# Cumulative sums spread by a broadcast transfer instead of by TensorE products, in a four-stage layer kernel

### What is the reference?

```python
# 128 heads of 64, 8 groups, state 128, chunk L = 128
dA = jnp.swapaxes(dtc, 2, 3) * A[None, None, :, None]
cs = jnp.cumsum(dA, axis=-1)
seg = cs[..., :, None] - cs[..., None, :]
Lmat = jnp.where(tri, jnp.exp(seg), 0.0)
xdt = xc * dtc[..., None]
scores = jnp.einsum('bclhn,bcshn->bchls', Cc, Bc) * Lmat
Ydiag = jnp.einsum('bchls,bcshp->bclhp', scores, xdt)
...
yg = y * jax.nn.silu(gate)
out = (yg_g * rstd).reshape(Bsz, S, INTER) * norm_w
return out @ out_proj_w.T
```

### What was edited?

The cumulative sums of the core's own tokens, 128 heads by 128 tokens, are stored once in DRAM. For each half a transfer of SyncE's queue reads the 8 rows of that half, 4 KB, and writes them to all 128 partitions, 512 KB, straight into a decay buffer; there are three such buffers now, two before. ScalarE makes all eight falls, in place, and one exponential over the eight heads. The three bf16 parts, their lines and the picking products go, as do VectorE's falls. In each round GpSimd makes the hi cast of the first of the two gate tiles, which ScalarE made before. `lora_left` moves into the part of SBUF that is given up after the second sublayer.

```diff
             loads.append((max(freed, first) if key[0] == "bc" else freed, at[key[:2]], key))
+    for j in range(3, HALVES):
+        loads.append((at["x", 2 * j - 1], at["x", 2 * j - 1] + 1, ("rows", j, 0)))
     return [key for _, _, key in sorted(loads)]
...
 
-        lora_left = sb("lora_left", [P, (KT + B_TILES) * LR])
-        a2_raw = lora_left[:, KT * LR:].rearrange("p (n r) -> p n r", r=LR)[:, :, 0:RANK]
         bca, bcs = sb("bc_conv", [P, N + P]), sb("bc_silu", [P, 2, N + P])
...
         dts, cs = (sb(n, [P, N]) for n in ("dts", "cs"))
-        cs_rest = dtz[:, 0:P]
-        cs_parts = dta.bitcast(BF16)[:, 0:CPARTS * P].rearrange("p (i t) -> p i t", i=CPARTS)
-        cs_lines = sb("cs_lines", [CPARTS * CB, D], BF16)
-        pick = sb("pick", [CPARTS * CB, CB], BF16)
+        cs_out = nc.dram_tensor("cs_out", (HEADS, P), F32, kind="Internal").ap()
         past_w = sb("past_w", [P, P])
         past_t, dt_t, cs_t, ecs_t = (sb(n, [P, HEADS]) for n in ("past_t", "dt_t", "cs_t", "ecs_t"))
         G = sb("cb", [P, 2, N])
 
-        E = (sb("decay", [P, HPH, P]), hid[:, :, :].rearrange("p a (b c) -> p (a b) c", b=2))
+        E = (sb("decay", [P, HPH, P]), sb("decay_too", [P, HPH, P]), hid[:, :, :].rearrange("p a (b c) -> p (a b) c", b=2))
         xps, xdt, xD = (sb(n, [P, 2, HC]) for n in ("x_past", "x_dt", "x_skip"))
...
                 lora_a = early.enter_context(nc.sbuf_tensor("lora_a", [P, KT, 3, LR], F32))
+                lora_left = early.enter_context(nc.sbuf_tensor("lora_left", [P, (KT + B_TILES) * LR], F32))
+                a2_raw = lora_left[:, KT * LR:].rearrange("p (n r) -> p n r", r=LR)[:, :, 0:RANK]
             q13, q2 = (layer.enter_context(nc.sbuf_tensor(n, shape, FP8)) for n, shape in (
...
             sp.dma_start(x[:, :, :], dram["x0"]).then_inc(S.x_in, 16)
+            def rows_load(j):
+
+                if j >= 3:
+                    sp.wait_ge(S.y_mm, 2 * j - 4)
+                sp.dma_start(E[j % 3][:, :, :].rearrange("p h t -> p (h t)"),
+                             cs_out[HPH * j:HPH * (j + 1), :].rearrange("h t -> (h t)").unsqueeze(0).broadcast_to([P, HPH * P]))\
+                  .then_inc(rows_in[j % 3], 16)
+
             for i, (name, n, _) in enumerate(load_order(order)):
+                if name == "rows":
+                    rows_load(n)
+                    continue
                 _, came, size = ring_of(name)
                 last = nth[name, n] - size
                 if i == 1:
                     sp.wait_ge(S.x_in, 16)
                 if (name, n) == ("x", 5):
-                    sp.wait_ge(S.cs_part, 2 * CPARTS - 1)
-                    for part in range(CPARTS):
-                        sp.dma_start(cs_lines[CB * part:CB * (part + 1), :].rearrange("g (h t) -> g h t", t=P),
-                                     cs_parts[:, part, :]).then_inc(S.cs_lined, 16)
+                    sp.wait_ge(S.dt_v, 5)
+                    sp.dma_start(cs_out, cs[:, OWN]).then_inc(S.cs_stored, 16)
+                    sp.wait_ge(S.cs_stored, 16)
+                    for j in range(3):
+                        rows_load(j)
                 if last >= 0:
...
                  .then_inc(S.split_lo, 1)
+
+            def high(k):
+
+                n = split_order[k]
+                wait_split(g, k)
+                g.wait_ge(S.split_hi, k)
+                g.tensor_copy(split_tile(w_hi, *n), wtile(*n)).then_inc(S.split_hi, 1)
 
...
             for q in range(HALVES + 1):
+                if q:
+                    high(split_beside(q)[0])
                 for k in split_beside(q):
...
             v.wait_ge(S.ident_in, 16)
-            for i in range(CPARTS):
-                rows = slice(CB * i, CB * (i + 1))
-                v.tensor_copy(pick[rows, :], ident[rows, rows]).then_inc(S.pick_set, 1)
             tay_split(0)
...
 
-            def cs_split():
-
-                rest = cs[:, OWN]
-                for i in range(CPARTS):
-                    if i:
-                        v.wait_ge(S.cs_part, 2 * i - 1)
-                        v.tensor_tensor(cs_rest, rest, cs_parts[:, i - 1, :], ALU.subtract).then_inc(S.cs_part, 1)
-                        rest = cs_rest
-                        v.wait_ge(S.cs_part, 2 * i)
-                    else:
-                        v.wait_ge(S.dt_v, 5)
-                    v.tensor_copy(cs_parts[:, i, :], rest).then_inc(S.cs_part, 1)
-
             def dt_past():
...
 
-            def seg(j):
-                v.wait_ge(S.cs_mm, 2 * j + 2)
-                for h in range(HPH // 2):
-                    ins = v.tensor_scalar(E[j % 2][:, h, :], bank[6][:, P * h:P * (h + 1)],
-                                          cs_t[:, HPH * j + h:HPH * j + h + 1], 0.0, ALU.subtract, ALU.min)
-                ins.then_inc(S.seg_done, 1)
-
             def x_tokens(j):
+                if j >= 2:
+                    v.wait_ge(S.y_inside, j - 1)
                 v.wait_ge(S.turn_mm, 2 * j + 2)
...
             def decays(j):
-                v.wait_ge(S.exp_done, 2 * j + 2)
+                v.wait_ge(S.exp_done, j + 1)
                 v.wait_ge(S.cb_done, 2 * (j // 2) + 2)
-                v.tensor_tensor(E[j % 2][:, :, :], E[j % 2][:, :, :], G[:, (j // 2) % 2, P:N].unsqueeze(1).broadcast_to([P, HPH, P]),
+                v.tensor_tensor(E[j % 3][:, :, :], E[j % 3][:, :, :], G[:, (j // 2) % 2, P:N].unsqueeze(1).broadcast_to([P, HPH, P]),
                                 ALU.mult).then_inc(S.m_done, 1)
...
                 if 1 <= q <= HALVES:
-                    seg(q - 1)
                     x_tokens(q - 1)
                 if q < HALVES:
                     x_conv(q, 0)
                 if q == 0:
                     dt_chain()
-                    cs_split()
                     dt_past()
...
                     a.wait_ge(S.dt_v, 6)
-                    a.wait_ge(S.cs_lined, 16 * CPARTS)
                 elif i == S13:
...
 
-                a.wait_ge(S.cs_mm, 2 * j + 2)
-                if j >= 2:
-                    a.wait_ge(S.y_mm, 2 * j - 2)
-                for h in range(HPH // 2, HPH):
-                    ins = a.activation(E[j % 2][:, h, :], bank[7][:, P * (h - HPH // 2):P * (h - HPH // 2 + 1)], ACT.Relu,
+                a.wait_ge(rows_in[j % 3], 16 * (j // 3 + 1))
+                for h in range(HPH):
+                    ins = a.activation(E[j % 3][:, h, :], E[j % 3][:, h, :], ACT.Relu,
                                        scale=-1.0, bias=cs_t[:, HPH * j + h:HPH * j + h + 1])
                 ins.then_inc(S.falls_done, 1)
 
             def decay_exp(j):
-                a.wait_ge(S.seg_done, j + 1)
-                half = HPH // 2
-                a.activation(E[j % 2][:, 0:half, :], E[j % 2][:, 0:half, :], ACT.Exp).then_inc(S.exp_done, 1)
                 a.wait_ge(S.falls_done, j + 1)
-                a.activation(E[j % 2][:, half:, :], E[j % 2][:, half:, :], ACT.Exp, scale=-1.0).then_inc(S.exp_done, 1)
+                a.activation(E[j % 3][:, :, :], E[j % 3][:, :, :], ACT.Exp, scale=-1.0).then_inc(S.exp_done, 1)
 
...
                     falls(q - 1)
-                for k in gates:
-                    high(k)
+                if gates:
+                    a.wait_ge(S.split_hi, gates[1])
+                    high(gates[1])
                 if q == 0:
...
 
-            def cs_rows(j):
-
-                if j >= 2:
-                    pe.wait_ge(S.y_inside, j - 1)
-                elif j:
-                    pe.wait_ge(S.seg_done, 1)
-                    pe.wait_ge(S.falls_done, 1)
-                if j == 0:
-                    pe.wait_ge(S.pick_set, CPARTS)
-                    pe.wait_ge(S.cs_lined, 16 * CPARTS)
-                for i in range(2):
-                    r = 2 * j + i
-                    pe.matmul(bank[6 + i][:, :], pick[:, r:r + 1].broadcast_to([CPARTS * CB, P]), cs_lines[:, :],
-                              start=True, stop=True).then_inc(S.cs_mm, 1)
-
             def turn_half(j):
...
                 g = (j // 2) % 2
-                pe.wait_ge(S.seg_done, min(j + 2, HALVES))
-                pe.wait_ge(S.falls_done, min(j + 2, HALVES))
-                if j == HALVES - 1:
+                if j:
                     pe.wait_ge(S.y_inside, j)
                 pe.wait_ge(S.xps_done, j + 1)
                 pe.matmul(bank[6][:, :], G[:, g, 0:P], xps[:, j % 2, :], start=True, stop=True).then_inc(S.y_mm, 1)
                 pe.wait_ge(S.m_done, j + 1)
                 for h in range(HPH):
                     c = slice(HEAD_DIM * h, HEAD_DIM * (h + 1))
-                    mm = pe.matmul(bank[7][:, c], E[j % 2][:, h, :], xdt[:, j % 2, c], start=True, stop=True)
+                    mm = pe.matmul(bank[7][:, c], E[j % 3][:, h, :], xdt[:, j % 2, c], start=True, stop=True)
                 mm.then_inc(S.y_mm, 1)
...
                         pe.wait_ge(S.dt_t_done, 3)
-                    cs_rows(q - 1)
                     turn_half(q - 1)
```

More of the change, by code:

```diff
@@ L51 @@
 GC = INTER // GROUPS
-CB, CPARTS = 32, 3
 CPAST = 4
```

(3 more changed lines are left out.)

### What did one profiled run look like?

The page is one execution under the profiler, slowest core; times in us unless marked ns, Lnnn a source line. Parts: engine busy times, 40 slices in busy tenths (PEclk is TensorE's granted clock), DMA queues, the critical chain, the costliest instruction groups (busy, mean ns, idle before and its releaser), DMA issues.

```text
span 493.5 us, 8017 instructions; the slowest of 8 cores (477.8 to 493.5 us)
## 1 busy us (share of the span) xinstructions
PE 462.8 (94%) x2873; PEld 383.1 (78%) x2873; DVE 377.0 (76%) x689; ACT 347.1 (70%) x579; POOL 251.0 (51%) x143
## 2 busy tenths in 40 slices
PE   8989998999979999999999999989999989898894
PEld 7978756999779899988779779758788777563783
DVE  3577676757689869679869679768889899775595
ACT  1345755433467999999988997896876996749453
POOL 0010050000012669788978796685867884864180
PEclk9999999999999999999999999998999999899998
DMA  7788993999964485876888989879676786447000
GB/s 200 220 252 258 265 226 69 247 260 258 289 231 142 135 248 170 259 207 206 203 277 239 265 268 271 181 234 285 137 260 189 230 306 213 142 152 262 0 1 23
DMA packets 32679, 102.15 MB, mean 207 GB/s; under 512 B 3600, under 2 KB 3728, under 8 KB 32608
## 3 DMA queue, kind: packets, MB, share of 16 engines
q1 hardware_dynamic: 21168, 75.08, 47.4%
q10 hardware_dynamic: 11296, 25.89, 22.2%
q0 software_dynamic: 176, 0.67, 0.7%
HBM read 101.27 MB, written 0.26 MB: 206 GB/s over the span
## 4 chain that ended last, share of the span: by engine, by line
PE 33%; DVE 22%; ACT 17%; DMA 17%; issue 6%; POOL 4%; ACTq 1%; DVEq 0%; POOLq 0%
DMA raw_ring<-w_x 8%; PE bank L1456 6%; DMA raw_ring<-w_B 5%; ACT w_hi L912 5%; PE bank L83 5%; PE bank L85 5%; PE bank L84 5%; DVE w_lo L513 3%; DVE x_conv_and_silu L703 3%; POOL w_lo L415 3%; PE bank L1436 2%; PE bank L1329 2%; DVE ternary L653 2%; PE bank L1249 2%; ACT stream L936 2%
## 5 line engine op out<-in xcount | busy, mean ns | idle before, releaser
L415 POOL TENSOR_TENSOR w_lo<-raw_ring,w_hi 128x1024 fp32r<-128x1024 f32 x62 | 157.1, 2554 | 136.3 <-DVE w_hi L497 78.1
L83 PE MATMUL bank<-x_turned_hi,w_hi 128*128 128x256 f32 x436 | 125.5, 288 | 3.4 <-DVE x_turned_lo L557 1.8
L84 PE MATMUL bank<-x_turned_lo,w_hi 128*128 128x256 f32 x436 | 123.3, 283 | 0.0
L85 PE MATMUL bank<-x_turned_hi,w_lo 128*128 128x256 f32 x436 | 123.1, 282 | 0.0
L912 ACT ACTIVATE w_hi<-raw_ring 128x1024 fp32r<-128x1024 f32 x75 | 77.3, 1050 | 22.4 <-DMA raw_ring<-w_x 15.1
L703 DVE SCALAR_TENSOR_TENSOR x_conv_and_silu<-bank,par,x_conv_and_silu 128x255 f32<-128x255 f32 (+2 forms) x192 | 77.4, 471 | 17.4 <-ACT x_conv_and_silu L1049 17.2
L83 PEld LDWEIGHTS bank<-x_turned_hi,w_hi 128*128 128x128 f32 x436 | 83.3, 191 | 7.3 <-DVE x_turned_lo L557 2.6
L84 PEld LDWEIGHTS bank<-x_turned_lo,w_hi 128*128 128x128 f32 x436 | 83.4, 191 | 1.0 <-issue 0.2
L85 PEld LDWEIGHTS bank<-x_turned_hi,w_lo 128*128 128x128 f32 x436 | 83.4, 191 | 0.0
L1456 PE MATMUL bank<-whole_ring,y_turned 128*128 128x512 f32 x128 | 58.9, 605 | 0.7 <-DMA whole_ring<-w_out 0.7
L653 DVE SCALAR_TENSOR_TENSOR ternary<-stream,thr,above 128x1024 fp8e4<-128x1024 f32 x24 | 38.9, 1643 | 24.1 <-ACT above L950 24.0
(11 more groups left out here) (189 smaller groups left out, 963.0 us busy)
## 6 DMA issues: line engine op xcount, KB each, us to landing
stream<-w_D ACTq DMA_DIRECT2D x48, 512.0 KB, 6.6
raw_ring<-w_x SPq DMA_DIRECT2D x32, 512.0 KB, 5.2
raw_ring<-w_gate SPq DMA_DIRECT2D x32, 512.0 KB, 7.3
whole_ring<-w_out SPq DMA_DIRECT2D x32, 512.0 KB, 7.8
raw_ring<-w_B SPq DMA_DIRECT2D x17, 512.0 KB, 7.8
raw_ring<-w_A SPq DMA_DIRECT2D x15, 512.0 KB, 5.9
whole_ring<-w_bc SPq DMA_DIRECT2D x8, 512.0 KB, 8.1
whole_ring<-w_fuse SPq DMA_DIRECT2D x4, 512.0 KB, 7.3
```

The source lines that it names most:

```text
L83: pe.matmul(out, lh, rh, start=start, stop=False)
L84: pe.matmul(out, lh, rl, start=False, stop=False)
L85: return pe.matmul(out, ll, rh, start=False, stop=stop)
L415: g.tensor_tensor(split_tile(w_lo, *n), wtile(*n), f32(split_tile(w_hi, *n)), ALU.subtract)\
```

### What were the times without the change?

| what | value |
|---|---|
| time, median of 3 runs | 498.56 us (493.66 to 499.38) |
| the profiled execution | 495.4 us; its slowest core's span is 493.5 us |
| TensorE busy (PE) | 462.8 us, 94% |
| VectorE (DVE) | 377.0 us, 76% |
| ScalarE (ACT) | 347.1 us, 70% |
| GpSimd (POOL) | 251.0 us, 51% |
| moved by DMA | 102.15 MB, 207 GB/s on average |
| chain that ended last | PE 33%, DVE 22%, ACT 17%, DMA 17%, issue 6%, POOL 4% |

### Did it help?

New time over old: 1.068, so slower.

The changed kernel took 530.0 us (median of 4 runs, 528.36 to 531.59), against 496.18 us for the kernel before beside it (4 runs): a ratio of 1.068, 95% interval [1.059, 1.077], some 34 us slower. Executions in which the cores of one die were over 1% longer at a lower granted clock are left out: one of five with the cast back on ScalarE, one of two with the cast alone, whose time is therefore that of a single execution without an interval, and one of the kernel before.

What follows compares the result with a forecast made beforehand. The prediction took TensorE, then VectorE near 400 us, to bound the scan. From 498.6 us it took 9 us for their lost work and added 2 us for the transfers: about 491 us, range 480 to 503.

Steps and rivals of the forecast that it cites:

- It now waits 58.2 us in all for ScalarE's casts, so the extra work fits into idle time: GpSimd in the scan: the added hi cast, perhaps 1.5 us on top of four 2.55 us subtractions, fits its idle time.
- ScalarE hardly moves: ScalarE per half: gains four falls, 1.5 us, loses one 1.05 us hi cast and part of one exponential's overhead.
- the danger: Weights' queue: 512 KB more each half, 8.4 MB in all; perhaps 2 us of the gain lost in four or so halves.
- a slower end: Row transfers ahead of weights, GpSimd delaying release of raw tiles: about 508 us; chance of over 2% slower 0.15.
- the DMA share (0.90): Share already reached at 300 to 330 us, so the added transfers cost perhaps 2 us in the fullest halves.
- late x tiles: In the slower end, x tiles come late by about 2 us in each of eight halves, behind the row transfers.
- The gain: Selective scan, about 180 to 450 us: some 9 us less, before perhaps 2 us lost to the transfers.
- On the path lie TensorE's 0.61 us where TensorE is the limit and VectorE's 1.3 us where VectorE is: Scan halves: about 11 x 0.6 us from spread products plus 3 x 1.0 us from falls, some 9 us less.

### Why was the prediction wrong?

The forecast was 491 us, some 8 us less than before, within 480 to 503; the kernel took 530.0 us, 34 us more than the kernel before beside it.

**The main cause is the hi cast of each round's first gate tile on GpSimd.** It made ScalarE, which takes its instructions in order, wait for an engine that itself waits for ScalarE later in the same round. Put alone into the kernel before, which took 493.7 us beside it, it gave 516.7 us (a single execution). In the changed kernel ScalarE waited 40.8 us for it, a wait that did not exist before, and the 15 rounds of the scan went from 252.0 to 283.7 us. The step that failed is "It now waits 58.2 us in all for ScalarE's casts, so the extra work fits into idle time". The size was nearly right (1.65 us measured, about 1.5 forecast). The place was wrong: GpSimd's idle time lies in mid-round, after its third subtraction, but the cast falls due right behind its two y sums, when ScalarE needs the result. The total of a wait says how much work fits, not whether it fits where it is due. Nor was an earlier place enough: with the cast put ahead of the two y sums the kernel took 536.6 us, for GpSimd then waited 48.2 us for the gate tile to arrive.

**"ScalarE hardly moves" counted work and not the chain.** Its busy time rose by only 4.6 us (347.1 to 351.7). But the eight falls (a subtraction and a clip for each head) now lie on the stretch of the loop from the gate cast to the second x cast, where four lay before. With 13 of the 16 transfers left out that write a half's sums to all partitions, moving the falls and the spreading on top of the cast took the time, as a ratio to the kernel before, from 1.047 (the single execution) to 1.070, some 11 us. Cast and falls together are enough for the whole loss: with both, but without these transfers, the kernel stood at 1.070 against 1.068 for the whole change.

**The transfers in the weights' queue were named as the danger, and their part is hidden here.** The text let them cost 2 us, and gave 508 us by them for a slower end. In the changed kernel they cost nothing that shows, since leaving 13 of 16 out left the ratio at 1.070. They are a second limit just under the first: with the cast back on ScalarE the kernel took 516.9 us with them and 501.5 us without. So without the cast on GpSimd, too, the time would have been above the range. The mechanism was only half seen. The forecast spoke of the DMA share (0.90) and of late x tiles; the queue itself waited 38.1 us for the y products that free the buffer, and the gate tiles stood behind that wait. With the cast back, ScalarE waited 16.6 us for gate tiles from 180 to 440 us, and for x tiles 9.2 us, against 11.3 us before the change. With the same bytes placed behind the gate tiles the kernel took 505.8 us.

**The gain did not show.** TensorE did lose its spread products and VectorE its falls (377.0 to 355.4 us busy), but these engines were no longer what the rounds waited for: from 300 to 330 us TensorE was busy 27.34 of 30 us where it had been full, and VectorE's wait for ScalarE's taps in the scan went from 17.2 to 46.2 us. Even with the cast back and the transfers left out the kernel was 1.3% slower, not 9 us faster. So the step "On the path lie TensorE's 0.61 us where TensorE is the limit and VectorE's 1.3 us where VectorE is" did not come true there either. That kernel still had all eight falls on ScalarE, and what takes those last 1.3% was not isolated. Leaving out four of the eight falls, in the kernel with the cast back and the transfers in, moved the ratio from 1.047 to 1.035, with intervals that overlap.

### What carries over to other kernels?

Before work moves to an engine with idle time, look up in the timeline when in the round the work falls due, what that engine does just then, and whether the engine that will wait for it is one it waits for itself. Such a loop through two engines can set the round however idle each is: here one round took 19.7 us from cast to cast, with ScalarE busy for 67% and GpSimd for 52% of the span. A load that must wait for a buffer goes behind the loads that need not, since in this queue the later loads waited with it. And when two limits lie close together, undoing one shows only the gap to the next: here the cast alone cost 23 us, and its undoing gave back 2.1 of the 6.8 hundredths of the time before, about 10 us.

### What did the runs show of the hardware?

With four of the eight falls put back on VectorE, in place in the buffer that the transfer had filled, the kernel took 551.8 us, the slowest of all. VectorE's subtract-and-clip of 128x128 took 0.337 us when it read PSUM, in the kernel before. In place in SBUF, on the first of three buffers, it took 273 ns at best, 1,058 ns in the median and 2,440 ns at most, the length of one of GpSimd's subtractions (2.4 us); where the two overlapped, four of them took 7.26 us beside three subtractions of 7.90 us in sum. The Trainium skill says in "SBUF — State Buffer", section "Who interferes with whom", that `tensor_scalar` can enter a mode of VectorE that shares a port pair with GpSimd, held for a whole instruction while the other fully blocks; the trace agrees, with 2,440 ns at most against 273 ns at best. So a VectorE instruction whose operand moves from PSUM to SBUF can become slower, if GpSimd is at work beside it.

The granted clock was lower as well: its mean on the slowest core went from 0.990 to 0.954. From 300 to 330 and from 390 to 420 us it was 0.92 and 0.89, against 1.00 before, and TensorE idled there for 2.7 and 4.5 of 30 us. Idle time in a stretch does not tell by itself where the clock falls: before the change TensorE idled for 3.05 of 30 us from 390 to 420 us, at 1.00. One fall can be followed in the changed kernel. TensorE waited 2.66 us for VectorE's convolution and started again at 326.08 us, and from 328 to 332 us the granted clock was 0.50, the level of 1.2 GHz. Eleven products in a row took 0.43 us each there in the chain that ended last; products of the same form took 0.23 us in the kernel before, at 1.00. Over the whole span TensorE was busy for 472.1 us against 462.8, with 32 products fewer. So some of the added time runs over the clock, behind the waits; how much was not isolated.
